# The first batch's expert routing in the third and fourth quad of the second batch's attention, its 48 scatters singly in quads five to eight

## The chip, the cores and the metric

The kernel runs on one core of a Trainium2 chip. The metric is the device time of one execution in microseconds (us); lower is better. Five engines work side by side, each through a queue of its own: TensorE (PE, with its weight loads as PEld), VectorE (DVE), ScalarE (ACT), GpSimd (POOL) and SyncE (SP), which issues most of the DMAs. GpSimd issues the indirect ones.

## The reference

Two batches of 1024 tokens with 256 channels in float32 go through four blocks, each followed by a residual sum and a layer norm:

```
x = layernorm(x + attention0(x))   # 16 heads, polynomial attention of degree 4, causal
x = layernorm(x + experts0(x))     # 2 experts, each token to one
x = layernorm(x + attention1(x))   # 32 heads of 8, softmax, causal
x = layernorm(x + experts1(x))     # 32 experts, each token to 6, and a shared one
```

The change concerns the routing of the last block, for the first batch:

```
scores = sigmoid(x @ gate_w)                       # 32 per token
topk_w, topk_i = top_k(scores, 6)
topk_w = topk_w / (sum(topk_w) + 1e-20)
routed = einsum('tef,efd,te->td', silu(x@wg)*(x@wu), wd, combine(topk_i, topk_w))
```

## The kernel before

One planner (`walk`) lays out all the work in one order by hand; each engine then runs its part of that order strictly in program order and waits on semaphores where another engine's result is needed. `Ring` objects hand out buffers and PSUM banks: `pairs` are two slots of two banks in the second attention, `singles` three single banks.

The second attention treats the heads of a batch in eight "quads" of four heads (`quads` = 8, G = 0 to 15 over both batches). Each quad has ten steps of scores, exponential and weighing, in two halves, numbered 0 to 9 over both chunks of queries. Beside them run the row maxima of the next quad (TensorE into single banks, VectorE reduces them, line 2848 and 2851), the copy of the maxima into the query rows by GpSimd (`cut_max`, line 354 and 3381, at places 0 and 2.8), the cut of the rows of the quad after next by GpSimd (`cut(G + 2)`, place 3.5, not in the last two quads), their transposes (`turn`, 7.2), and the normalization of the quad before (2.5). Further work is put between the steps as a list of (place, function), sorted by place; `during_second(b, quad)` returns such a list for a quad. The first quads of batch 1 also hold batch 0's last output projection and its norms (the first chunk's in quad 0, the second's in quad 1), the last one batch 1's first output projection and norm.

The routing of part 0 (all eight token tiles of the first batch; `PARTS`) is a chain:
- `turn` x4 and `logits`: TensorE transposes and 32 small matmuls, ScalarE copies and the exponential of the sigmoid (quad 4, places 0.5 to 5.3);
- `scores` = `shares`, `best`, `others`: VectorE makes the scores, the top eight, and takes the six out (quad 6, places 4.6, 6.6, 8.6);
- `pick`, `rank`, `slots`: VectorE again, with two matmuls for the rank, finds each token's six row numbers `where` (quad 7, places 0.1, 0.4, 2.6). `rank` takes a single bank and gives it back at its last step;
- `scatter`: GpSimd sends each of the eight tiles' rows (128 rows of 320 numbers) to `many_x` in DRAM once per chosen expert, 8 x 6 = 48 indirect DMAs of 128 rows (quad 7, all at place 2.7, in groups of four; line 3451);
- `experts`: which expert each of the first sorted tiles belongs to (quad 7, place 5).

Quad 7 further brings the shared expert's weights and two parts of the sparse experts' (SyncE, 2.3), does a first piece of the shared expert (6.4) and turns the first tiles of part 1 (9.4). Behind it, `amid_last` and `plan_sparse` route parts 1 and 2 (the halves of the second batch), with 24 scatters each, and then the sorted tiles go in pairs through their experts. The loads of the first pairs wait for the first batch's 48 scatters (`bring_pair`), and so does the first addition of the shared expert (`shared_add`).

Of the kernel before, what the change touches and what calls it, by code (L numbers as in the profile page):

```python
# [42 lines left out]
PARTS = ((0, 0, TILES), (1, 0, HALF), (1, HALF, HALF))  # L43

# [312 lines left out]
def build_program(nc, ins, out):  # L357
    ctx = ExitStack()
    with ctx:
# [113 lines left out]
        def walk(work_of):  # L473
# [1103 lines left out]
            def plan_many_route(part, dst, free):  # L1577
# [72 lines left out]
                def scatter(first):  # L1650
                    for i in range(first, first + 4):
                        scattered[b].event("many", i)
                    do("many_scatter", part=part, first=first)
# [3 lines left out]
                            scatter=[lambda i=i: scatter(i) for i in range(t0 * TOP_K, (t0 + n) * TOP_K, 4)])  # L1657
# [12 lines left out]
            def during_second(b, quad):  # L1670
# [3 lines left out]
                if b == 0 or quad < 2:  # L1674
                    return []
# [10 lines left out]
                if quad == 4:  # L1686
                    first = (latest["PE"],)
                    second_route.append(plan_many_route(0, M.x_turned[0], lambda: first))
                    parts = [lambda part=part: part(take, give) for part in (*second_route[0]["turn"], second_route[0]["logits"])]
                    return [(0.5 + 1.2 * n, part) for n, part in enumerate(parts)]  # L1690
                if quad == 6:
# [5 lines left out]
                    shares, best, others = second_route[0]["scores"]  # L1697
                    return [(1, bring_early), (4.6, shares), (6.6, best), (8.6, others)]
                if quad < 7:
                    return []  # L1700
# [28 lines left out]
                route = second_route[0]  # L1729
                places = [(0.1, route["pick"]), (0.4, lambda: route["rank"](take_single, give_single)), (2.6, route["slots"])]  # L1730
                places += [(2.7, part) for part in route["scatter"]]
                places += [(2.3, bring), (5, lambda: route["experts"](take_single, give_single)), (6.4, first_shared)]
# [1555 lines left out]
        def _(pool):  # L3288
# [155 lines left out]
            def many_scatter(part, first):  # L3444
# [4 lines left out]
                for i in range(first, first + 4):  # L3449
                    t, k = i // TOP_K, i % TOP_K  # L3450
                    pool.indirect_dma_start(many_x, bass.IndirectOffsetOnAxis(M.where[:, b, t, k:k + 1], 0),  # L3451
                                            rows[:, b * TILES + t, :], None).then_inc(scattered[b].by("many", i), DMA)
# [90 lines left out]
```

## Time and profile before

| | us |
|---|---|
| median of 3 runs (lowest, highest) | 1727.93 (1718.87, 1732.18) |
| the profiled execution | 1729.0 |
| its span, first to last instruction | 1727.2 |
| TensorE busy | 1369.7 |
| VectorE busy | 1066.5 |
| ScalarE busy | 845.2 |
| GpSimd busy | 547.8 |

Times inside the span are us from its start. The mean granted TensorE clock is 0.864 of full speed. Busy times of different engines overlap, and the share of the span is an average over stages that have different limits. In the timelines a row gives start, duration, engine, line, operation, output and input, and in brackets the engine's idle time before it with what ended it; "remote" and "issue" mean that the profile shows nothing that was waited for.

### The profile page before, as it was taken

How to read it: one execution, taken by the hardware profiler on the slowest of the kernel's cores; microseconds unless marked ns; L12 is line 12 of the kernel's file. 1: busy time of each engine (PE TensorE's matmuls, PEld its weight loads, DVE VectorE, ACT ScalarE, POOL GpSimd, SP SyncE). 2: the span in 40 equal slices, each digit the busy share in tenths (PEclk: the TensorE clock that was granted, in tenths of full speed). 3: DMA queues.
4: the chain of work that ended last, by engine and by line, in shares of the span. 5: the costliest groups of instructions: out<-in, count | busy, mean ns of one | idle time of the engine just before them, and what ended most of it. 6: DMA issues, size and time to landing. Idle time of an engine off the chain costs nothing.

```text
span 1727.2 us, 29168 instructions
## 1 busy us (share of the span) xinstructions
PE 1369.7 (79%) x10928; PEld 890.0 (52%) x10928; DVE 1066.5 (62%) x2783; ACT 845.2 (49%) x1232; POOL 547.8 (32%) x666
## 2 busy tenths in 40 slices
PE   6466746786799997899988989899981755988986
PEld 4233433353678775444445444445431433878875
DVE  7755696658443547788766767787860351544566
ACT  2577626766433342376753656676741310544451
POOL 6466254446110103101100110101127055455551
PEclk9588976888899998599988898899985577999998
DMA  2590000002201100000000000000133052555775
GB/s 84 198 354 28 1 1 1 1 10 98 83 31 44 40 20 25 1 2 2 2 2 1 2 1 1 2 2 2 63 121 130 34 205 105 166 168 176 226 230 225
DMA packets 69088, 124.50 MB, mean 72 GB/s; under 512 B 7318, under 2 KB 55126, under 8 KB 67928
## 3 DMA queue, kind: packets, MB, share of 16 engines
q1 hardware_dynamic: 56664, 85.92, 15.3%
q0 software_dynamic: 12288, 36.72, 5.8%
q8 instruction: 91, 1.49, 0.4%
q14 instruction: 45, 0.37, 0.1%
HBM read 60.22 MB, written 62.39 MB: 71 GB/s over the span
## 4 chain that ended last, share of the span: by engine, by line
PE 47%; DVE 29%; ACT 8%; issue 6%; POOL 4%; another core or an unknown queue 3%; DMA 2%; SPq 0%; POOLq 0%; ACTq 0%; DVEq 0%
PE psum L2174 8%; DVE psum L2848 8%; PE psum L2291 7%; PE psum L2479 5%; PE psum L2386 5%; PE psum L2263 5%; DVE probs L2868 4%; PE psum L349 3%; ACT probs L2592 3%; PE psum L2407 3%; PE psum L2502 3%; PE psum L2234 3%; DVE neg_max L2851 2%; PE psum L2195 2%
## 5 line engine op out<-in xcount | busy, mean ns | idle before, releaser
L2592 ACT ACTIVATE probs<-psum 128x1024 f32<-128x1024 f32 (+1 forms) x480 | 438.6, 942 | 231.2 <-PE psum L2278 118.5
L2848 DVE CUSTOM_DVE_ANT_0 psum<-psum,stage 128x512 f32<-128x512 f32 (+3 forms) x512 | 287.0, 619 | 73.1 <-PE psum L2234 72.9
L2263 PE MATMUL psum<-qt,kt 32*128 32x512 f32 (+6 forms) x1152 | 251.1, 465 | 59.4 <-ACT probs L2592 21.5
L2234 PE MATMUL psum<-kt,qt 32*128 32x512 f32 (+3 forms) x768 | 216.7, 461 | 25.8 <-DVE neg_max L2848 16.7
L2263 PEld LDWEIGHTS psum<-qt,kt 32*128 32x128 f32 (+1 forms) x1152 | 111.9, 203 | 228.8 <-issue 102.2
L2868 DVE TENSOR_TENSOR probs<-probs 128x1024 f32<-128x1024 f32 (+1 forms) x136 | 168.4, 1286 | 83.6 <-ACT probs L2592 83.1
L2291 PE MATMUL psum<-probs,v 128*32 128x256 f32 (+3 forms) x2048 | 181.6, 456 | 1.9 <-POOL probs L3389 1.9
L354 POOL TENSOR_SCALAR q_rows<-neg_max 128x16 fp32r<-128x16 f32 x32 | 7.1, 221 | 515.9 <-DVE neg_max L2858 345.0
L3458 POOL DMA_INDIRECT results<-sp_y,sp_row x128 | 125.6, 981 | 115.9 <-ACT sp_y L2651 62.4
L2234 PEld LDWEIGHTS psum<-kt,qt 32*128 32x128 f32 x768 | 102.9, 198 | 57.6 <-DVE neg_max L2848 36.3
L2851 DVE TENSOR_REDUCE neg_max<-psum 128x1 f32<-128x256 f32 (+3 forms) x256 | 111.3, 483 | 19.9 <-PE psum L2234 19.4
L3451 POOL DMA_INDIRECT many_x<-rows,where x96 | 92.5, 963 | 95.6 <-DVE where L3042 54.5
L2174 PE MATMUL psum<-ident,q_rows 128*128 128x128 f32 x384 | 67.2, 317 | 60.7 <-ACT k_rows L2521 40.0
L3389 POOL TENSOR_SCALAR_AFFINE_SELECT probs<-probs 128x512 f32<-128x512 f32 x64 | 61.2, 968 | 133.6 <-DVE probs L2868 132.5
L2291 PE MATMUL psum<-probs,stage 128*32 128x256 f32 (+2 forms) x1280 | 103.5, 414 | 0.0
L2386 PE MATMUL psum<-sp_w,sp_xt 128*128 x512 | 96.0, 330 | 2.5 <-issue 1.2
L2174 PEld LDWEIGHTS psum<-ident,q_rows 128*128 128x128 f32 x384 | 48.2, 160 | 85.6 <-DVE q_rows L2825 49.8
L2386 PEld LDWEIGHTS psum<-sp_w,sp_xt 128*128 128x128 f32 x512 | 86.4, 192 | 11.1 <-issue 8.0
L2291 PEld LDWEIGHTS psum<-probs,v 128*32 128x32 f32 x2048 | 53.2, 117 | 50.6 <-issue 37.6
L3124 DVE TENSOR_TENSOR sp_hid<-psum,sp_silu 128x192 f32<-128x192 f32 x64 | 22.8, 356 | 91.1 <-ACT sp_silu L2642 77.1
L2174 PE MATMUL psum<-ident,k_rows 128*128 128x128 f32 x256 | 46.3, 336 | 32.9 <-POOL k_rows L354 24.7
L2848 DVE DVE_READ_ACCUMULATOR2_ANT neg_max<- 128x1 f32 x512 | 71.5, 140 | 0.0
(331 smaller groups left out, 2700.9 us busy)
## 6 DMA issues: line engine op xcount, KB each, us to landing
many_x<-blank SPq DMA_DIRECT2D x2, 10240.0 KB, 50.3
sp_xs<-many_x SPq DMA_DIRECT2D x64, 320.0 KB
sp_w<-in_sparse SPq DMA_DIRECT2D x8, 1280.0 KB, 6.9
x_turned<-results SPq DMA_DIRECT2D x8, 768.0 KB
sp_back<-results SPq DMA_DIRECT2D x8, 768.0 KB, 9.1
sorted_x<-blank SPq DMA_DIRECT2D x2, 1152.0 KB, 7.5
sorted_y<-y SPq DMA_DIRECT2D x18, 128.0 KB, 1.7
rows<-in_x SPq DMA_DIRECT2D x4, 512.0 KB, 7.5
```

Source lines behind the costliest of these rows:

```text
L2174: inst = pe.transpose(dst[:, i * P:(i + 1) * P], tile, ident[:])
L2234: scored_max[i] = pe.matmul(psum[:, base:base + (k1 - k0) * P], A.qt[rows, q_slot, tile * P:(tile + 1) * P], A.kt[rows, k_slot, k0 * P:k1 ...
L2263: inst = pe.matmul(psum[:, base - early:base + QCH - q0], A.kt[rows, k_slot, key * P:(key + 1) * P], A.qt[rows, q_slot, c * QCH + q0 - ear ...
L2291: inst = pe.matmul(psum[32 * h:32 * h + 32, bank + q0:bank + q1], A.v_of(b)[:, key, col:col + 32], A.probs[:, slot, h, at:at + q1 - q0], s ...
L2386: inst = pe.matmul(psum[:, at:at + GATED], M.xt[:, x_slot, n * CH + k * P:n * CH + (k + 1) * P], M.w[:, bass.ds(which[2 * p + n], 1), k * ...
L2479: inst = pe.matmul(dst, a[:, x_slot, k, cols], S.parts[name, half][:, e, k, part, :].rearrange("p a n -> p (a n)"), start=k == 0 and a is ...
L2592: act.activation(dst, view, ACT.Exp if A.softmax else ACT.Square).then_inc(exped.by(A.layer, b, quad, c, step, h0), 1)
L2848: inst = dve.tensor_tensor_reduce(src, src, causal_bf[:, (4 - cols) * P:4 * P], -1.0, -MASKED, ALU.add, ALU.min, dst)
L2851: inst = dve.tensor_reduce(dst, src, X_AXIS, ALU.max, negate=True)
L2868: dve.tensor_tensor(dst, dst, dst, ALU.mult).then_inc(raised.by(A.layer, b, quad, c, step, h0), 1)
L3451: pool.indirect_dma_start(many_x, bass.IndirectOffsetOnAxis(M.where[:, b, t, k:k + 1], 0), rows[:, b * TILES + t, :], None).then_inc(scatt ...
L3458: pool.indirect_dma_start(results, bass.IndirectOffsetOnAxis(M.row[:, row_slot, n:n + 1], 0), M.y[:, y_slot, n * CH:(n + 1) * CH], None).t ...
```

## The change

The same instructions run with the same data. Their places are new: turn and logits in quad 2 instead of 4; shares, best and others in quad 3 (places 1, 2.2, 3.4) instead of 6; pick, rank and slots in quad 3 (4.6, 6.4, 8.6) instead of 7, the rank with one of the two `pairs` slots instead of a single bank; and the 48 scatters one by one, spread evenly over quads 4 to 7 (13, 12, 12 and 11, every 0.8125 places, up to place 9 of quad 7), instead of all at place 2.7 of quad 7. `experts` stays where it was. Parts 1 and 2 keep their places; their scatters are planned one by one too, directly after each other as before.

```diff
+ROUTED_FROM, SCATTERED_IN = 2, (4.0, 7.9)
...
-                def scatter(first):
-                    for i in range(first, first + 4):
-                        scattered[b].event("many", i)
-                    do("many_scatter", part=part, first=first)
+                def scatter(i):
+                    scattered[b].event("many", i)
+                    do("many_scatter", part=part, i=i)
...
-                if b == 0 or quad < 2:
+                if b == 0 or quad < ROUTED_FROM:
                     return []
...
-                if quad == 4:
+                work = []
+                if quad == ROUTED_FROM:
                     first = (latest["PE"],)
                     second_route.append(plan_many_route(0, M.x_turned[0], lambda: first))
                     parts = [lambda part=part: part(take, give) for part in (*second_route[0]["turn"], second_route[0]["logits"])]
                     return [(0.5 + 1.2 * n, part) for n, part in enumerate(parts)]
+                route = second_route[0]
+                if quad == ROUTED_FROM + 1:
+                    work += [(at, part) for at, part in zip((1, 2.2, 3.4), route["scores"])]
+                    work += [(4.6, route["pick"]), (6.4, lambda: route["rank"](take, give)), (8.6, route["slots"])]
+                for n, part in enumerate(route["scatter"]):
+                    at = SCATTERED_IN[0] + n // 1 * 1 * (SCATTERED_IN[1] - SCATTERED_IN[0]) / len(route["scatter"])
+                    if int(at) == quad:
+                        work.append((10 * (at - quad), part))
                 if quad == 6:
...
-                    shares, best, others = second_route[0]["scores"]
-                    return [(1, bring_early), (4.6, shares), (6.6, best), (8.6, others)]
+                    work.append((1, bring_early))
                 if quad < 7:
-                    return []
+                    return work
...
-                route = second_route[0]
-                places = [(0.1, route["pick"]), (0.4, lambda: route["rank"](take_single, give_single)), (2.6, route["slots"])]
-                places += [(2.7, part) for part in route["scatter"]]
-                places += [(2.3, bring), (5, lambda: route["experts"](take_single, give_single)), (6.4, first_shared)]
+                places = work + [(2.3, bring), (5, lambda: route["experts"](take_single, give_single)), (6.4, first_shared)]
                 return places + [(9.4, lambda: turn_third(0)), (9.7, lambda: turn_third(2))]
...
-                for i in range(first, first + 4):
-                    t, k = i // TOP_K, i % TOP_K
-                    pool.indirect_dma_start(many_x, bass.IndirectOffsetOnAxis(M.where[:, b, t, k:k + 1], 0),
-                                            rows[:, b * TILES + t, :], None).then_inc(scattered[b].by("many", i), DMA)
+                t, k = i // TOP_K, i % TOP_K
+                pool.indirect_dma_start(many_x, bass.IndirectOffsetOnAxis(M.where[:, b, t, k:k + 1], 0),
+                                        rows[:, b * TILES + t, :], None).then_inc(scattered[b].by("many", i), DMA)
```

## Rows read from the trace of the kernel before

**Rows 1.** The page: each engine's busy time; the last chain by engine.
```profile
PE 1369.7 (79%) x10928; PEld 890.0 (52%) x10928; DVE 1066.5 (62%) x2783; ACT 845.2 (49%) x1232; POOL 547.8 (32%) x666
...
PE 47%; DVE 29%; ACT 8%; issue 6%; POOL 4%; another core or an unknown queue 3%; DMA 2%; SPq 0%; POOLq 0%; ACTq 0%; DVEq 0%
```

**Rows 2.** Busy times by quad: PE, PEld, DVE, ACT, POOL, clock, DMA.
```profile
1018.20:1066.30 48.10, 41.99 (x424) 22.48 (x416) 30.89 (x100) 26.46 (x31) 4.16 (x12) 0.79 0.01 1
1066.30:1105.20 38.90, 33.60 (x392) 16.35 (x384) 28.88 (x98) 25.31 (x30) 4.13 (x11) 0.82 0.01 1
1105.20:1135.86 30.66, 29.08 (x392) 14.95 (x384) 25.25 (x84) 22.19 (x27) 4.15 (x11) 1.00 0.01 2
1135.86:1166.50 30.64, 29.08 (x392) 14.97 (x384) 25.20 (x84) 22.17 (x27) 4.16 (x11) 1.00 0.01 2
1166.50:1204.65 38.15, 36.40 (x440) 20.04 (x432) 25.55 (x84) 24.85 (x32) 4.16 (x12) 0.91 0.01 2
1235.58:1266.00 30.42, 27.55 (x370) 13.22 (x366) 28.85 (x111) 20.25 (x25) 0.91 (x5) 1.00 0.24 88
1266.00:1364.50 98.50, 49.74 (x362) 25.13 (x358) 20.73 (x69) 27.86 (x32) 46.87 (x50) 0.61 0.31 113
1364.50:1384.50 20.00, 18.61 (x92) 12.42 (x93) 12.76 (x52) 5.05 (x6) 0.00 (x0) 0.63 0.30 113
```

**Rows 3.** GpSimd's timeline: maxima copies, the cut's end, first and last scatter.
```profile
1135.86 0.22 POOL L354 TENSOR_SCALAR q_rows<-neg_max 128x16 fp32r<-128x16 f32 x1 [16.44 <-DVE neg_max L2858]
...
1145.71 0.22 POOL L354 TENSOR_SCALAR q_rows<-neg_max 128x16 fp32r<-128x16 f32 x1 [9.31 <-DVE neg_max L2848]
...
1149.67 0.41 POOL L354 TENSOR_SCALAR k_rows<-qk 128x256 fp32r<-128x256 f32 x1
...
1279.53 1.07 POOL L3451 DMA_INDIRECT many_x<-rows,where  x1 [12.81 <-DVE passed L3085]
...
1339.12 0.96 POOL L3451 DMA_INDIRECT many_x<-rows,where  x1 [0.30 <-issue]
```

**Rows 4.** The chain from 1266 to 1365 us, by line.
```profile
by line: issue 37.7%; another core or an unknown queue 12.1%; PE psum L2291 8.8%; PE psum L349 8.6%; PE psum L2263 7.7%; PE psum L2174 3.3%; PE psum L2278 2.1%; ACT probs L2592 2.1%; PE psum L2314 1.8%; DVE rows L2913 1.4%; ACT L2612 1.3%; 
```

**Rows 5.** Busy times as in rows 2, ten us of Q7.
```profile
1310.00:1320.00 10.00, 2.05 (x5) 1.34 (x5) 0.00 (x0) 0.00 (x0) 7.69 (x8) 0.50 0.36 131
```

**Rows 6.** ScalarE's timeline in Q7; in brackets the idle time before.
```profile
1331.62 0.59 ACT L2659 ACTIVATE s_silu<-psum 96x512 f32<-96x512 f32 x1 [25.68 <-remote]
```

**Rows 7.** VectorE's timeline: pick's first, a normalization's first, slots' last.
```profile
1265.75 0.42 DVE L2952 TENSOR_TENSOR mask<-rest,score 128x256 bf16<-128x256 f32 x1
...
1274.74 0.36 DVE L2877 RECIPROCAL o_rcp<-psum 128x32 f32<-128x32 f32 x1
...
1278.51 0.19 DVE L3042 TENSOR_SCALAR where<-best 128x48 int32<-128x48 f32 x1
```

**Rows 8.** Busy times as in rows 2, behind the norm in Q1.
```profile
1082.00:1084.00 2.00, 0.20 (x2) 0.21 (x3) 2.00 (x8) 1.99 (x3) 0.00 (x0) 0.58 0.00 0
```

**Rows 9.** First layer: its 16 scatters, the last of eight, two copies.
```profile
L3418 POOL DMA_INDIRECT sorted_x<-rows,where x16: 957/963/2016, 382.1 to 517.1; - x16
...
517.09 0.96 POOL L3418 DMA_INDIRECT sorted_x<-rows,where  x1 [0.30 <-issue]
...
509.71 0.60 ACT L2521 ACTIVATE ht_hi<-psum 128x512 fp32r<-128x512 f32 x1 [1.21 <-PE psum L2174]
...
518.85 0.60 ACT L2521 ACTIVATE ht_hi<-psum 128x512 fp32r<-128x512 f32 x1 [4.58 <-remote]
```

**Rows 10.** The sparse stage: its scatters (min/median/max ns), its busy times.
```profile
L3458 POOL DMA_INDIRECT results<-sp_y,sp_row x128: 954/961/1544, 1478.7 to 1695.3; - x128
...
1471.00:1690.00 219.00, 192.90 (x1142) 174.03 (x1142) 116.84 (x423) 106.85 (x254) 120.91 (x124) 0.96 0.63 196
```

**Rows 11.** GpSimd's last scatter of batch 1, and VectorE's timeline there.
```profile
1453.82 0.96 POOL L3451 DMA_INDIRECT many_x<-rows,where  x1 [0.30 <-issue]
...
1457.87 1.23 DVE L3146 TENSOR_TENSOR sp_seed<-psum,rows 128x1024 f32<-128x1024 f32 x1 [19.14 <-remote]
```

More of the change, by code:

```diff
@@ L1648, in experts @@
                     do("many_which", part=part, at=at, free=banks_free)
-                def scatter(first):
-                    for i in range(first, first + 4):
-                        scattered[b].event("many", i)
-                    do("many_scatter", part=part, first=first)
+                def scatter(i):
+                    scattered[b].event("many", i)
+                    do("many_scatter", part=part, i=i)
                 return dict(turn=[lambda take, give, t=t: turn(t, take, give) for t in range(t0, t0 + n, 2)], logits=logits,
                             score=score, scores=(shares, best, others), pick=pick, rank=rank, slots=slots, go_on=go_on, experts=experts,
-                            scatter=[lambda i=i: scatter(i) for i in range(t0 * TOP_K, (t0 + n) * TOP_K, 4)])
+                            scatter=[lambda i=i: scatter(i) for i in range(t0 * TOP_K, (t0 + n) * TOP_K)])
             def bring_experts(n, free):
@@ L3442, in many_setup, with many_scatter @@
                 pool.memset(restart[:, :, 0:1], 0.0).then_inc(pool_set.by("many", ml), 1)
-            def many_scatter(part, first):
+            def many_scatter(part, i):
                 b = PARTS[part][0]
```

## The prediction

> **What bounds the kernel now.** I began with the page: TensorE is busy 79% of the span and the chain of work that ended last runs through it for only 47%, VectorE 29% [rows 1]. An average over stages says nothing here, so the next view was the table of busy times cut at the starts of the quads of the second batch's attention. I call them Q0 to Q7 (the title's "third quad" is Q2). I found the cuts in GpSimd's timeline: the copy of the second half of the row maxima (line 354) opens each quad [rows 3]. The reader should see [rows 2]: Q2 and Q3 take 30.7 us each at full granted clock (1.00, the 2.4 GHz level) with TensorE busy 29.1; Q4, which now holds the eight-token-tile turn and the router's logits, 38.2; Q6, with three of VectorE's routing steps, 30.4; and Q7, which holds the rest of the routing and all 48 scatters, 98.5 us up to the next logits, with TensorE busy only 49.7 at a mean clock of 0.61.
>
> So Q7 is the place. Its chain says what the time is: 37.7% "issue" and 12.1% "another core or an unknown queue", that is 49 of 99 us in which the next instruction of an engine had nothing visible to wait for [rows 4]. These stretches lie inside GpSimd's 48 scatters, which run back to back, one each 1.27 us, from 1279.5 to 1340.1 [rows 3]. In that time TensorE gets through five matmuls in 10 us and the DMA engines are only 0.36 busy [rows 5], while ScalarE stands 25.7 us before a silu whose inputs were ready [rows 6]. What exactly is held up the trace doesn't show. It does show that it ends with the run of scatters. The later runs (24 and 24 scatters for the two halves of batch 1) do the same: VectorE stands 19.1 us and goes on at 1457.9, 3 us behind the last scatter [rows 11]. Nothing of the change touches these two.
>
> **The change part by part.** The sum is made against the profiled execution's own 1729.0 us (span 1727.2 and 1.8 around it); the median of the three runs, 1727.9, is 1.1 below.
>
> (a) Turn and logits from Q4 to Q2. Q4 is 7.5 us longer than Q2 and Q3 [rows 2]; the same instructions meet the same kind of quad. Q4 falls to 30.7, Q2 rises to 38.2: 0 net. The second batch is not concerned, and the first batch's rows are normed by the end of Q1.
>
> (b) VectorE's routing from Q6 and Q7 into Q3. Q6 has VectorE busy 28.85, Q2 25.25, so the first three steps are 3.6 us; pick, rank and slots fill VectorE from 1265.75 to 1278.70, less some 0.8 for a normalization of two instructions between them: 12.2 [rows 2, 7]. Q3 gets 15.8 us more on an engine that is busy 25.2 of its 30.6 us. Lower end: it never idles, 25.2 + 15.8 = 41.0, so +10.4. Upper end: the row maxima that are queued behind each block leave TensorE without free banks, it idles, and its clock falls. The norm in Q1 is the row for that: Q1 takes 38.9 us, 8.2 more than Q2, of which 4.5 are TensorE's higher busy time (33.6 against 29.1) at the lower clock, and 3.7 the hole itself [rows 2, 8]. Pick, rank and slots are three such blocks; the rank moreover holds one of only two pairs of PSUM banks (it took a single bank in Q7) until its last step. Holes of about 2.5, 4.5 and 2.5, plus the lower clock (0.50, 1.2 GHz) over the last half of the quad (half as much again as in Q1, so 7), and 5 carried into Q4 give +21.5. I take +16, the middle: at the lower clock the next hole shrinks, for VectorE then has room.
>
> (c) What leaves Q6 and Q7. Q6 loses 3.6 us of VectorE time, though it is no longer than Q3 today: between 0 and 3.6, I take 1.3. In Q7 the routing block delays the normalization, which VectorE begins at 1274.74 [rows 7], by about 2 us; that is in (e).
>
> (d) The scatters in Q4 to Q7. GpSimd has 4.2 us of work per quad [rows 2], and 12 scatters add 12 x 1.27 = 15.2: it has room. But nothing spaces them: an indirect DMA whose indices are there is issued as soon as GpSimd reaches it, so they bunch between its waits. In program order a quad now has about three behind the quad's first maxima copy, one behind the second copy (+9.9 us), and eight behind the cut of the rows (+14.2 us) [rows 3]. Q6 has no cut and again eight in a run, Q7 eleven. Who is queued behind: the next quad's maxima copy, which is due 5 us after the run ends (8 x 1.27 = 10.1 us, from +15.5 to +25.6 of 30.7), and the cut, 1.3 us later, which stands at place 3.5 of the quad's ten and is turned at 7.2. A run of eight exists in the trace of before: the second batch's scatters in the first layer's experts, eight at 1.27 us each, the last issued by 518.05 [rows 9]. TensorE goes on beside it, but ScalarE's copy at 518.85, right behind its end, comes after 4.58 us idle where the same copy elsewhere waits 1.21: 3.4 us late [rows 9]. The other bound is the sparse stage, where 124 such scatters, in twos, cost TensorE little: busy 192.9 of 219 us [rows 10]. Per run of eight 0 to 3.4 us, and up to 4.5 more if the clock falls for it. I take 3.4, as attention waits on ScalarE closely: 3 x 3.4 = +10.2 in Q4 to Q6. The eleven of Q7 last 3.8 us longer: 3.4 + about 2.6 = 6.
>
> (e) Q7 without the long run. Today 98.5 us. Removing the 49 us of chain that are stall leaves 49.5. The 2 us of (c) and a higher clock take off some of the rest (TensorE's 49.7 busy us at a clock of 0.61 would be some 33 to 36 at 1.0), but the chain over the output projection, the norm and the table loads stays, and Q0 and Q1 show that such steps pull the clock down (0.79 and 0.82) [rows 2]. 47 us, from 41 to 55. With the 6 of (d), 53: 45.5 us less.
>
> (f) Behind Q7: the 20.0 us before the next scatters ran at a clock of 0.63 with TensorE busy 18.6 [rows 2]. If it comes in at a higher clock, 0 to 4 us less; the VectorE work in it doesn't shrink. I take 1.5. The runs of 24 stay as they are. The weights brought in Q6 and Q7 keep their places on SyncE's queue, and nothing waits for them early.
>
> Sum: 16 - 1.3 + 10.2 - 45.5 - 1.5 = -22.1, so 1706.9 in the profile's terms and 1706 against the median.
>
> **A rule weighed.** GpSimd's scatters now run beside VectorE, which was idle for most of the long run. Of the scatters in the sparse stage, where VectorE is busy 116.8 of 219 us, the median is 961 ns and the worst 1544 ns; of the 16 in the first layer one took 2016 ns [rows 9, 10]. By the Trainium skill (SBUF — State Buffer, "A bandwidth-pool intuition that's wrong (but worth ruling out)"), a GpSimd DMA of some 620 ns took some 3100 ns beside a VectorE copy that locks their shared port, because descriptors can't be written. That speaks against this change. By that page's figure, as an estimate, a quad's 12 scatters would take GpSimd 37 us and more of its 31. The trace disagrees in its medians, and its worst case stays a third under that; no row shows a scatter beside this attention's row maxima.
>
> **The rivals.**
> A. Short runs cost nothing. For: the sparse stage [rows 10]; TensorE ran beside the run of eight. Against: the late copy [rows 9]. Then 10.2 and 6 fall away: 1690.
> B. Q3 piles up. As in (b) at its upper end, +21.5, and each run of eight drops the clock once (+4.5 in two of three quads): 1706 + 5.5 + 9 = 1720. For: Q1, where 3.6 us of VectorE work cost 8.2.
> C. Slower: a scatter costs its stall wherever it is put, the time only moves into denser quads. Priced by 49 / 48 = 1.03 us each: 37 of them in Q4 to Q6 are 38, plus 4.5 in each of three quads for the clock, 13.5; Q7 becomes 47 + 11.3 = 58.3 instead of 98.5. 1729.0 + 16 - 1.3 + 38 + 13.5 - 40.2 - 1.5 = 1753.5, so 1752. It decides from 0.8 us a scatter on: without any interference I am at 1690.7, and 48 x 0.8 is what separates that from 1729. My own value is 16.2 / 48 = 0.34. Against it: two at a time cost nearly nothing.
> D. The change doesn't do what it says: the stall of Q7 isn't of the scatters but of what else is there (weights on their way in, the table loads, the projection), and stays. 1727.9 + 16 + 10.2 - 1.3 - 2 = 1751, less if it shrinks in part; 1740 to 1751. For: the DMA engines are 0.36 busy [rows 5], so the scatters don't fill them. The Trainium skill (DMA: Bandwidth & Descriptors, "Queues, rings and completion order") says that each DMA engine takes turns between its queues, packet by packet, so by that page the scatters' traffic would hold no other queue up for tens of us. Against: three runs, and in each the stall ends with it [rows 3, 11].
> E. GpSimd becomes late, because a scatter beside VectorE is slow. It decides where a scatter takes more than (30.7 - 4.2) / 12 = 2.2 us, against 0.96 in the median, 1.54 at worst in the sparse stage and 2.02 at worst of the 16 in the first layer [rows 2, 9, 10]; then the maxima copies come late in each of Q4 to Q6. Priced at half as long again as the worst, 3.0 us (0.8 over, 12 times, in three quads): 29 us more, 1735.
>
> **How the numbers follow.** Forecast 1706, chance 0.42, within some 10 us. A 0.22, B 0.17, C 0.10, D 0.06, E 0.03. A measurement of this kernel can tell about 1% from no change: 17.3 us, so the bounds are 1710.6 and 1745.2. Faster: three fifths of the forecast's case, all of A, a quarter of B: 0.52. Slower: most of C and half of D: 0.11. The rest 0.37. The range runs from 1684 (A with Q3 at its lower end of 10.4) to 1734, which takes in B and half of E; above it lie C and D with 0.16.
>
> **What would show it.** In the profile of the changed kernel: Q2 near 38 and Q4 near 31 plus its run; Q3 at 41 to 52 with holes of TensorE in front of VectorE's rank; the 48 scatters in runs of three, one and eight; ScalarE late by about 3 us at the end of each run of eight and no later; Q7 at 47 to 55 instead of 98.5, and its "issue" gone. Q7 still near 90 is D; Q4 to Q6 at 43 or more are C. I would be wrong in size if Q3 cost 25 or more, or if the stall began sooner in a run than the 7 us that the run of eight suggests.

## The result and the profile after

The changed kernel takes 1738.3 us in the median of 16 runs (1733.3 to 1745.9), the kernel before 1731.7 in 16 runs beside them: a ratio of 1.0053, 95% interval 1.0032 to 1.0073. So it is slower by half a per cent, where I forecast 1706, and 1684 to 1734. Its profiled execution has a span of 1732.0 us.

First the table by quad of the changed kernel, cut as in [rows 2]: Q2 to Q6, Q7 up to the next logits, and from there to the next scatters.

```profile
1106.94:1145.12 38.18, 36.40 (x440) 20.13 (x432) 25.54 (x84) 24.83 (x32) 4.13 (x12) 0.91 0.01 2
1145.12:1191.28 46.16, 34.41 (x386) 17.78 (x382) 39.92 (x149) 22.23 (x26) 5.20 (x12) 0.84 0.02 5
1191.28:1236.02 44.74, 37.33 (x400) 18.86 (x395) 25.83 (x84) 22.82 (x27) 15.83 (x23) 0.75 0.12 45
1236.02:1276.38 40.36, 35.46 (x392) 18.52 (x384) 25.77 (x84) 22.39 (x27) 15.82 (x23) 0.79 0.14 50
1276.38:1318.74 42.36, 34.86 (x374) 15.70 (x366) 25.92 (x83) 20.93 (x25) 12.52 (x16) 0.72 0.30 110
1318.74:1371.67 52.93, 37.20 (x360) 19.23 (x356) 9.74 (x31) 27.94 (x32) 11.03 (x13) 0.84 0.26 96
1371.67:1389.53 17.86, 16.49 (x92) 10.76 (x93) 12.76 (x52) 5.06 (x6) 0.00 (x0) 0.71 0.34 126
```

Against [rows 2]: Q2 is 7.5 us longer, Q3 15.5, Q4 to Q6 together 28.0 (127.5 for 99.5), Q7 45.6 shorter, and the piece behind it 2.1 shorter. With the 7.5 that left Q4, the quads with scatters are 35.5 us over their old length. The rest of the span differs by +1.5: +1.7 ahead of Q2 and -0.2 behind the table. Everything is where I put it but the cost of the scatters in Q4 to Q6.

Now inside Q5. GpSimd's timeline of the changed kernel: the run of three, the first and the last of the run of eight, the next maxima copy.

```profile
1236.83 1.01 POOL L3455 DMA_INDIRECT many_x<-rows,where  x1 [0.28 <-POOL q_rows L3386]
...
1254.54 1.02 POOL L3455 DMA_INDIRECT many_x<-rows,where  x1 [0.28 <-POOL k_rows L355]
...
1263.45 0.96 POOL L3455 DMA_INDIRECT many_x<-rows,where  x1 [0.30 <-issue]
1276.38 0.21 POOL L355 TENSOR_SCALAR q_rows<-neg_max 128x16 fp32r<-128x16 f32 x1 [11.97 <-DVE neg_max L2863]
```

And the busy times of the same kernel in pieces of 2 us beside the run of eight (columns as in rows 2), with ScalarE's timeline at the end of the two runs.

```profile
1256.00:1258.00 2.00, 2.00 (x24) 0.69 (x22) 0.12 (x1) 1.91 (x3) 1.70 (x2) 1.00 0.45 164
1258.00:1260.00 2.00, 1.49 (x16) 0.53 (x12) 1.18 (x3) 1.39 (x2) 1.39 (x3) 1.00 0.29 108
1260.00:1262.00 2.00, 1.13 (x12) 0.35 (x11) 0.23 (x2) 0.00 (x0) 1.57 (x2) 0.88 0.38 138
1262.00:1264.00 2.00, 0.07 (x1) 0.07 (x1) 0.76 (x2) 0.91 (x1) 1.51 (x2) 0.50 0.38 141
1264.00:1266.00 2.00, 2.00 (x18) 0.75 (x19) 0.76 (x2) 0.11 (x1) 0.41 (x1) 0.50 0.29 105
```

```profile
1241.10 1.94 ACT L2597 ACTIVATE probs<-psum 128x1024 f32<-128x1024 f32 x2 [2.65 <-remote]
...
1263.09 1.02 ACT L2597 ACTIVATE probs<-psum 128x1024 f32<-128x1024 f32 x1 [3.27 <-remote]
```

TensorE goes on at full rate for the first 3.5 us of the run of eight, then thins out from 24 to 16 to 12 to one matmul in 2 us. ScalarE stands 3.3 us, as I had read in [rows 9]. But the run of three does it too (2.65 us, from 1.6 us behind its start), and behind both the clock is granted at 0.50 (1.2 GHz) for 6 to 8 us: from 1242 to 1250 behind the three, from 1262 to 1268 behind the eight. GpSimd itself is in time: it waits 12.0 us for VectorE before the next maxima copy.

### The profile page after: what moved, and what is told of

It is laid out like the page before. It is cut to its first block, busy times and chain, and to the rows that moved or that the text cites. A ratio compares the mean times of both kernels' runs of the same rounds, so it can differ in the third digit from the quotient of the medians.

```text
span 1732.0 us, 29161 instructions
## 1 busy us (share of the span) xinstructions
PE 1385.6 (80%) x10928; PEld 897.7 (52%) x10928; DVE 1066.7 (62%) x2783; ACT 847.2 (49%) x1232; POOL 546.1 (32%) x666
## 4 chain that ended last, share of the span: by engine, by line
PE 48%; DVE 28%; ACT 8%; issue 6%; POOL 4%; another core or an unknown queue 4%; DMA 2%; SPq 0%; POOLq 0%; DVEq 0%; ACTq 0%
PE psum L2179 8%; PE psum L2296 7%; DVE psum L2853 7%; PE psum L2484 5%; PE psum L2268 5%; DVE probs L2873 4%; PE psum L2391 4%; ACT probs L2597 3%; PE psum L2239 3%; PE psum L2507 3%; PE psum L2412 3%; PE psum L350 3%; DVE neg_max L2856 2%; PE psum L2200 2%
## 5 line engine op out<-in xcount | busy, mean ns | idle before, releaser
L2268 PE MATMUL psum<-qt,kt 32*128 32x512 f32 (+6 forms) x1152 | 255.8, 473 | 61.6 <-ACT probs L2597 29.4
L2239 PE MATMUL psum<-kt,qt 32*128 32x512 f32 (+3 forms) x768 | 222.7, 476 | 43.4 <-DVE neg_max L2853 31.8
L2179 PE MATMUL psum<-ident,q_rows 128*128 128x128 f32 x384 | 71.8, 333 | 60.5 <-ACT k_rows L2526 37.7
L2296 PE MATMUL psum<-probs,stage 128*32 128x256 f32 (+2 forms) x1280 | 109.0, 434 | 1.7 <-ACT o_cols L2526 1.7
L2179 PEld LDWEIGHTS psum<-ident,q_rows 128*128 128x128 f32 x384 | 51.5, 168 | 87.2 <-DVE q_rows L2830 47.6
L2296 PEld LDWEIGHTS psum<-probs,v 128*32 128x32 f32 x2048 | 53.2, 117 | 51.5 <-issue 38.0
L2656 ACT ACTIVATE sp_y<-psum,sp_chosen 128x256 f32<-128x256 f32 x128 | 53.9, 475 | 36.3 <-PE psum L2412 20.5
## 6 DMA issues: line engine op xcount, KB each, us to landing
sp_w<-in_sparse SPq DMA_DIRECT2D x8, 1280.0 KB, 7.9
```

The lines of the kernel that those rows point to most:

```text
L2179: inst = pe.transpose(dst[:, i * P:(i + 1) * P], tile, ident[:])
L2239: scored_max[i] = pe.matmul(psum[:, base:base + (k1 - k0) * P], A.qt[rows, q_slot, tile * P:(tile + 1) * P], A.kt[rows, k_slot, k0 * P:k1 ...
L2268: inst = pe.matmul(psum[:, base - early:base + QCH - q0], A.kt[rows, k_slot, key * P:(key + 1) * P], A.qt[rows, q_slot, c * QCH + q0 - ear ...
L2296: inst = pe.matmul(psum[32 * h:32 * h + 32, bank + q0:bank + q1], A.v_of(b)[:, key, col:col + 32], A.probs[:, slot, h, at:at + q1 - q0], s ...
```

## The experiments

My theory after the result: what costs is the length of a run of scatters, each of which stops TensorE, VectorE and ScalarE until it ends and pulls the clock down behind it. The main rivals: each scatter costs the same wherever it stands (C), VectorE's routing in Q3 has an after-effect, or GpSimd is late. In the tables "Q4 to Q6" is cut at the same maxima copies as above.

**Only the routing moved.** Edit of the changed kernel, and its expectation:

```
                 for n, part in enumerate(route["scatter"]):
...
-                    if int(at) == quad:
-                        work.append((10 * (at - quad), part))
+                    if quad == 7:
+                        work.append((2.7, part))
```

> The changed kernel with VectorE's routing in Q3 as in the change, but all 48 scatters back at their old place, place 2.7 of Q7, in one run. If the excess of the changed kernel in Q4 to Q6 (44.7, 40.4 and 42.4 us against some 31) is the scatters', then Q3 stays at 46, Q4 to Q6 fall to 30 to 32 each, and Q7 up to the next logits is about as long as before, some 96 us (98.5 less the 2 us of routing in it): in all 1732 + 15.5 - 4 = 1742 to 1746. Rival (the routing's own after-effect, a clock or buffers that don't recover behind Q3): Q4 to Q6 stay at 38 or more and the time is 1765 or more.

1750.5 us, 1.0091 of the kernel before (1.0054 to 1.0128). Its Q3, Q4 to Q6, and Q7 up to the next logits:

```profile
1146.37:1192.62 46.25, 34.51 (x386) 17.82 (x382) 39.98 (x149) 22.22 (x26) 4.15 (x11) 0.84 0.01 1
1192.62:1283.61 90.99, 86.49 (x1150) 43.28 (x1142) 75.70 (x249) 65.06 (x77) 9.20 (x27) 0.99 0.08 31
1283.61:1385.26 101.65, 46.22 (x360) 22.17 (x356) 10.12 (x31) 27.95 (x32) 46.63 (x50) 0.65 0.30 110
```

Q3's 15.5 us are the routing's, with no after-effect: Q4 to Q6 run at a clock of 0.99. So all of the 36.5 us between 91.0 and the changed kernel's 127.5 are the scatters'. The row for those 127.5, to be set against the middle one here:

```profile
1191.28:1318.74 127.46, 107.65 (x1150) 53.07 (x1145) 77.53 (x249) 66.15 (x77) 44.17 (x62) 0.75 0.19 68
```

The same 1150 matmuls keep TensorE busy for 107.7 us instead of 86.5: 21.2 us are the clock, and the other 15.3 are standing. One thing came out longer than I expected: Q7, with its routing gone, took 101.7 us and not 96. Its run of 48 began 1.1 us into the quad instead of 13.5 [rows 3], so that more of the quad's work was still to be done beside it; I ran nothing that shows this to be the reason, and the time lies above the 1742 to 1746 that I expected.

**The scatters spaced.** Before each of the first 48, GpSimd waits for the last TensorE step ahead of it in the order of work; in the second and third kernel their places are in addition drawn together by twos and fours.

```
-                do("many_scatter", part=part, i=i)
+                do("many_scatter", part=part, i=i, after=(latest["PE"],) if part == 0 else ())
...
+                for e in after:
+                    q.wait_ge(*e)
...
-   at = SCATTERED_IN[0] + n // 1 * 1 * (...)
+   at = SCATTERED_IN[0] + n // 4 * 4 * (...)     (fours only; // 2 * 2 for pairs)
```

> The changed kernel, but before each of the 48 scatters GpSimd waits for the last TensorE step that stands ahead of it in the order of work, so that they go out singly, 2 to 3 us apart. Theory 'run' (what costs is the length of a run, a scatter alone costs next to nothing): Q4 to Q6 at 31 to 33 us each, the time 1738 - 33 = 1702 to 1710. Rival 'each' (every scatter costs about 1 us wherever it stands, my case C): Q4 to Q6 stay at 40 to 45, the time 1735 to 1745. Rival 'late' (GpSimd, now waiting, brings the maxima copies late): Q4 to Q6 longer than 45, TensorE idle before them, 1750 or more.

> As the kernel with single scatters spaced, but in pairs, 5 us apart. Theory 'run': pairs cost little too, as in the sparse stage: Q4 to Q6 at 31 to 34, 1702 to 1712. Rival 'each': 1735 to 1745, as with single ones.

> As the kernel with single scatters spaced, but in fours, 10 us apart. In the changed kernel TensorE thins out from about the third scatter of a run (1238.8 and 1259 us in Q5). Theory 'run': a four costs 1 to 2 us and three fours stand in a quad: Q4 to Q6 at 34 to 37, 1712 to 1722, between pairs and eights. Rival 'each': as with single ones, 1735 to 1745.

| scatters in Q4 to Q6 | Q4 to Q6, us | time, us | ratio to before, 95% |
|---|---|---|---|
| none (routing only) | 91.0 | 1750.5 | 1.0091 (1.0054 to 1.0128) |
| single | 96.1 | 1695.3 | 0.9804 (0.9770 to 0.9837) |
| pairs | 97.7 | 1704.2 | 0.9865 (0.9836 to 0.9893) |
| fours | 114.6 | 1720.0 | 0.9942 (0.9912 to 0.9972) |
| as changed (three, one, eight; four, eight in Q6) | 127.5 | 1738.3 | 1.0053 (1.0032 to 1.0073) |

The order is that of the run lengths. The cut leaves out what falls ahead of it: the first scatters of each kernel stand at the end of Q3, which takes 47.3 us with single ones, 48.6 with pairs and 51.1 with fours, against 46.2 as changed. Two expectations were missed: the single ones' time (1695.3) is under its 1702 to 1710, and the fours cost 2.6 us each in the three quads instead of 1 to 2 (114.6 us for at most 111). The rows of the kernel with single scatters (Q4 to Q6, then Q7) and of the one with fours (Q4 to Q6):

```profile
1191.62:1287.67 96.05, 88.82 (x1138) 43.91 (x1134) 75.56 (x247) 64.44 (x77) 44.20 (x62) 0.96 0.25 92
1287.67:1331.20 43.53, 36.18 (x360) 18.75 (x356) 9.74 (x31) 27.57 (x32) 11.05 (x13) 0.90 0.33 117
```

```profile
1199.28:1313.83 114.55, 98.94 (x1121) 49.64 (x1121) 74.57 (x241) 64.23 (x75) 44.23 (x62) 0.84 0.21 76
```

GpSimd is as busy in each (44.2 us), the clock goes from 0.96 to 0.84 to 0.75 as the runs grow. C, as I had priced it, falls with the single ones: 36 scatters, most of them 2 to 3 us apart (two groups of four remain, where GpSimd caught up), cost 5.1 us together, 0.14 each. Its place was right. The spaced kernel also gives Q7 without interference: 43.5 us, so that the changed kernel's run of eleven there costs 9.4.

**What of a scatter it is.** Base is the kernel with only the routing moved. At the places that the changed kernel gives its scatters in Q4 to Q6 stand 37 idle operations: scatters of 32 rows instead of 128, scatters of rows of 256 bytes instead of 1280, groups of six small memsets, plain DMAs of the same rows without indices.

```
+            def beside(i):
+                t, k = i // TOP_K, i % TOP_K
+                pool.indirect_dma_start(aside_x, bass.IndirectOffsetOnAxis(M.where[0:32, 0, t, k:k + 1], 0),
+                                        rows[0:32, t, :], None).then_inc(aside.by(i), DMA)
   or           ... M.where[:, 0, t, k:k + 1] ... rows[:, t, 0:64] ...
   or           pool.dma_start(aside_x[i * P:(i + 1) * P, :], rows[:, t, :]).then_inc(aside.by(i), DMA)
   or           6 x: pool.memset(pace[:], 0.0).then_inc(paced.by(i, n), 1); q.wait_ge(paced, i, n)
```

> The kernel with only the routing moved (Q4 to Q6 together 91.0 us, the 48 scatters in one run in Q7), plus 37 idle scatters at the places that the changed kernel gives them in Q4 to Q6, each of 32 rows of 1280 bytes into a DRAM tensor that nothing reads. Full scatters of 128 rows stand there at 127.5 us in the changed kernel, 36.5 more. Theory 'descriptors' (what holds the engines up grows with the rows that a scatter writes): a quarter of the excess or less, Q4 to Q6 at 91 to 100 us, the issues shorter than 961 ns. Rival 'issue' (it is GpSimd's issuing of an indirect DMA, whatever its size): 120 us or more.

> The same with 37 idle scatters of all 128 rows, but of 256 bytes each instead of 1280: a fifth of the bytes, the same number of descriptors. Theory 'descriptors' and rival 'issue' both: the excess stays, Q4 to Q6 at 120 to 130 us. Rival 'bytes' (the traffic of the rows): Q4 to Q6 at 91 to 100 us.

> The kernel with only the routing moved (Q4 to Q6 together 91.0 us), with 37 groups of six small GpSimd memsets (0.93 us a group) at the places that the changed kernel gives its scatters in Q4 to Q6: GpSimd as busy as with the scatters, but nothing goes out as a DMA. Theory 'issue' (the engines are held up by GpSimd issuing DMAs): Q4 to Q6 at 91 to 94 us. Rival 'GpSimd busy' (the maxima copies and cuts queued behind it come late, or its port is shared): 110 us or more, as the 127.5 of the changed kernel.

> The same with 37 plain DMAs of GpSimd (no indices, the same 128 rows of 1280 bytes into consecutive DRAM rows that nothing reads) in place of the groups of memsets. Narrower or fewer rows changed nothing. Theory 'indirect' (it is the indirect DMA, whose descriptors are made at run time): Q4 to Q6 at 91 to 98 us. Rival 'any DMA of GpSimd': 115 us or more.

Q4 to Q6 of the four, in this order:

```profile
1192.71:1323.69 130.98, 109.60 (x1150) 53.42 (x1142) 77.53 (x249) 65.64 (x77) 40.62 (x62) 0.73 0.10 33
```

```profile
1193.52:1320.24 126.72, 106.72 (x1154) 52.34 (x1152) 77.61 (x249) 65.97 (x77) 44.10 (x62) 0.77 0.08 31
```

```profile
1192.34:1283.40 91.06, 86.56 (x1150) 43.35 (x1146) 75.81 (x249) 65.17 (x77) 31.98 (x243) 0.99 0.08 31
```

```profile
1186.72:1278.42 91.70, 87.36 (x1154) 43.62 (x1150) 75.82 (x249) 65.08 (x77) 28.88 (x62) 0.98 0.27 95
```

A quarter of the rows or a fifth of the bytes change next to nothing (131.0 and 126.7 for 127.5, DMA share 0.10 and 0.08 for 0.19). GpSimd's occupation is not it (91.1, with a group of memsets 0.93 us long where a scatter takes 0.96), and the plain DMAs, with the same bytes in less time (share 0.27), cost 0.7 us (91.7), though eight of them went out in one run of 4.3 us. A scatter run of about that length, the three in Q5, did stop ScalarE; a longer run of plain DMAs was not tried. What these four leave is the issuing of indirect DMAs close behind each other. My theory 'descriptors' was wrong and so was 'bytes'; 'issue' and 'indirect' together are what is left. Single runs of 1788.8, 1784.9, 1751.8 and 1749.5 us belong to them.

**A gap behind each scatter, nothing moved.** If that is so, the kernel before needs only a gap in its runs. Small memsets of GpSimd, each waiting for the one before, make it: six behind each of the first 48 scatters, three behind all 96, and one behind all 96.

```
                     pool.indirect_dma_start(many_x, ...).then_inc(scattered[b].by("many", i), DMA)
+                    for m in range(3):
+                        pool.memset(pace[:], 0.0).then_inc(paced.by(part, i, m), 1)
+                        q.wait_ge(paced, part, i, m)
```

> The kernel before, nothing moved; only behind each of the first 48 scatters in Q7 six small memsets of GpSimd (0.93 us), so that one goes out each 2.2 us instead of each 1.27, from 1279.5 to some 1384. Theory 'run' (the stall of Q7 is of scatters too close to each other): Q7 up to the next logits falls from 98.5 to 52 to 62 us, the next 24 scatters, for which GpSimd is free at 1384, go out where they did or little earlier (1384.5), and the stage behind gains through its stalls only: 1700 to 1722, and with the routing's 15.5 us in Q3 not paid. Rival 'what else is in Q7' (my case D): nothing changes, 1728 or more.

> The kernel before, with three small memsets (0.47 us) behind each of all 96 scatters: one goes out each 1.7 us, 48 in 83 us (to 1362) and 24 in 41 us each. Theory 'run' with a gap of 0.75 us being enough: Q7 at 52 to 62, the later runs without their stalls, 1675 to 1695. Rival 'gap too short' (it takes the 1.2 us of the kernels paced by six): part of the stalls stays, Q7 at 75 to 90, 1705 to 1730.

> The kernel before with one small memset (0.16 us) behind each of the 96 scatters: interval about 1.4 us, gap about 0.45. Theory 'gap, with a threshold between 0.3 and 0.73': either the full stall (1727 to 1735) or none (then 96 x 0.3 us less of scatters than with three memsets, 1670 to 1690). Rival 'share' (the engines get through in proportion to the free time between two issues): part of the stall, 1700 to 1722.

The ratios are to runs of the kernel before that were made beside each (medians 1734.1 and 1730.9 us).

| memsets behind each | interval, us | Q7 to the next logits, us | time, us | ratio to before, 95% |
|---|---|---|---|---|
| none (before) | 1.27 | 98.5 | 1731.7 | 1 |
| one, all 96 | 1.36 | 93.0 | 1718.0 | 0.9928 (0.9906 to 0.9951) |
| three, all 96 | 1.69 | 47.5 | 1696.8 | 0.9764 (0.9731 to 0.9797) |
| six, first 48 | 2.17 | 47.2 | 1737.5 | 1.0019 (1.0003 to 1.0035) |

The 49 us of stall in [rows 4] are gone at an interval of 1.69 us and nearly whole at 1.36. The same ten us as in [rows 5], of the kernel with one memset and of the one with three:

```profile
1310.00:1320.00 10.00, 0.38 (x1) 0.00 (x0) 0.14 (x1) 0.00 (x0) 7.98 (x15) 0.50 0.34 125
```

```profile
1310.00:1320.00 10.00, 6.29 (x48) 4.57 (x41) 1.56 (x5) 5.18 (x8) 7.82 (x23) 0.72 0.27 98
```

So in Q7 the effect has an edge between these two intervals, and TensorE doesn't get through in proportion. In total the one-memset kernel lands in the range of 'share' (1718.0), by 5.5 us in Q7 and the rest behind it, which a threshold alone doesn't give.

The stall doesn't begin with the run either. Two stretches of Q7 in the kernel before, whose run begins at 1279.5, and one in the kernel with one memset, whose run begins at 1280.0 (columns as in rows 2):

```profile
1280.00:1290.00 10.00, 7.95 (x60) 3.68 (x59) 1.33 (x7) 5.03 (x6) 7.56 (x9) 0.67 0.47 180
1290.00:1300.00 10.00, 5.41 (x23) 2.10 (x21) 0.00 (x0) 0.58 (x1) 7.56 (x9) 0.97 0.36 131
```

```profile
1290.00:1300.00 10.00, 10.00 (x54) 5.16 (x52) 1.91 (x2) 5.84 (x6) 8.05 (x15) 0.95 0.34 124
```

In the kernel before TensorE works until 1295.4, 15.9 us into the run, with no hole longer than 2.1 us (ScalarE stands from 1290.6 on); in the kernel with one memset it is busy without a break from 10 to 20 us into the run. I had read the stall as lasting as long as the run.

The kernel with six missed its expectation: 1737.5 instead of 1700 to 1722, though its Q7 was cured (47.2 us, where I expected 52 to 62, as for the one with three). VectorE's timeline in it shows where the time went:

```profile
1386.20 1.23 DVE L3150 TENSOR_TENSOR rows<-psum,rows 128x1024 f32<-128x1024 f32 x1 [45.34 <-issue]
```

This addition writes rows that the first 48 scatters read; in the code it waits for the last of them (`q.wait_ge(scattered[0], "many", TILES * TOP_K - 1)`), now at 1384. Behind it the two halves' scatters followed without a gap, 48 in a run. The stall in Q7 and the queue of scatters behind it are two different bounds, and I had counted only the first. With three memsets the same wait is 22.2 us.

**What is left after the stall.** Three kernels ask for it: the spaced one with six or with three memsets behind each of the later 48 scatters, and the three-memset one with routing and first scatters some 15 us earlier. A fourth tries to cheapen the routing's 15.5 us, spread over Q2, Q3 and Q4.

```
   spread over three quads:
-   (Q3) zip((1, 2.2, 3.4), route["scores"]), (4.6, pick), (6.4, rank), (8.6, slots)
+   (Q2) (7, shares), (9, best)   (Q3) (1, others), (5, pick)   (Q4) (1, rank), (6.4, slots); scatters from 5.0
   earlier, on the kernel before with three memsets:
-   (Q6) (4.6, shares), (6.6, best), (8.6, others)   (Q7) (0.1, pick), (0.4, rank), (2.6, slots), (2.7, all scatters)
+   (Q5) (4.6, shares), (6.6, best), (8.6, others)   (Q6) (1.1, pick), (3.6, rank), (6.6, slots), (7, four scatters)
+   (Q7) (0.1, the other 44)
```

> The kernel with the first 48 scatters spaced singly (1695.3 us), and behind each of the 48 scatters of the second batch's two halves six small memsets of GpSimd, one after the other, some 1.5 us, so that they too go out some 2.7 us apart instead of in two runs of 24 at 1.27 us. Each of these runs holds VectorE or TensorE up by 17 to 19 us. Theory 'run': of 2 x 18 us of stall most goes, less what GpSimd, now longer by 2 x 35 us, is late for the sparse stage (the last scatter some 30 us after its old time): 1675 to 1695. Rival 'pace is not enough' (it needs GpSimd idle, not merely busy elsewhere): 1710 or more, the stalls twice as long.

> The kernel with the first 48 scatters spaced singly over Q4 to Q7 (1695.3 us), and three small memsets (0.47 us) behind each of the later 48: intervals of 1.7 us instead of 1.27. Part 1's scatters then take 41 us from some 1351, part 2's from 1392 to 1433, and the first scatter of the sparse stage comes at some 1437 instead of 1448.7. Theory 'gap' (0.73 us between two is enough): 1681 to 1690. Rival 'queue' (the sparse stage waits for GpSimd's last scatter, not for the stalls): 1693 to 1700, as with six memsets, only less.

> The kernel with the 48 scatters spaced singly (1695.3 us), and VectorE's routing spread over the free time of three quads: the first two steps at the end of Q2, the third and pick in Q3, rank and slots in Q4, the scatters from Q5 on. Theory 'pile' (Q3's 15.5 us are VectorE's shortage in one quad, whose spare time is 5.4 us): Q3 at 31 to 34, Q4 at 34 to 38, so 8 to 11 us less in these two, and some 2 back for closer scatters: 1685 to 1691. Rival 'step' (each VectorE block costs TensorE a hole wherever it stands, as the 3.6 us in Q1 cost 8.2): the same 12 to 16 us, 1693 to 1700.

> The kernel before with all 96 scatters paced by three memsets (1696.8 us), the routing's first three steps moved from Q6 to Q5 (as cheap there), pick, rank and slots from Q7 to Q6, four scatters in Q6 and the other 44 from the start of Q7: the first 48 end some 17 us earlier, and VectorE's 22.2 us of waiting for the last of them before it adds to the same rows (1343.2 to 1365.4) mostly go. Theory 'queue': Q6 some 4 to 8 us longer for the three blocks, Q7's early part 2 to 3 shorter, then 10 to 17 us less: 1680 to 1692. Rival 'pile' (the blocks cost in Q6 what they did in Q3, 15.5 us): 1696 to 1705.

| kernel | time, us | ratio to before, 95% |
|---|---|---|
| spaced, later ones with six memsets | 1705.7 | 0.9872 (0.9834 to 0.9910) |
| spaced, later ones with three memsets | 1683.6 | 0.9737 (0.9692 to 0.9782) |
| spaced, routing spread over three quads | 1704.9 | 0.9850 (0.9794 to 0.9906) |
| three memsets, routing and scatters earlier | 1689.1 | 0.9761 (0.9718 to 0.9804) |

With six memsets VectorE and TensorE wait for nothing longer than 6.2 us between 1352 and 1457, so the stalls of the later runs are gone, and still the time was longer than without any (1695.3) and outside the expected 1675 to 1695: the queue ended late. GpSimd's first scatter of the sparse stage, with its idle time, in the spaced kernel, with six memsets and with three:

```profile
1448.69 0.96 POOL L3464 DMA_INDIRECT results<-sp_y,sp_row  x1 [23.25 <-ACT sp_y L2656]
```

```profile
1458.05 0.97 POOL L3471 DMA_INDIRECT results<-sp_y,sp_row  x1 [0.63 <-POOL pace L3464]
```

```profile
1435.65 0.97 POOL L3471 DMA_INDIRECT results<-sp_y,sp_row  x1 [0.63 <-POOL pace L3464]
```

In the first GpSimd waits 23 us for the stage, in the other two the stage has waited for GpSimd. Three memsets keep the queue short enough to win 11.7 us on the spaced kernel: 1683.6 us is the best of the study, 2.6% under the kernel before.

Spreading the routing brought nothing: 1704.9 us, above both expectations (1685 to 1691, 1693 to 1700), though with these four runs (1691.1 to 1706.2) it isn't clear of the spaced kernel's 1695.3 either. Its Q3, Q4 and Q5:

```profile
1147.48:1183.89 36.41, 33.04 (x392) 16.86 (x384) 29.84 (x109) 22.39 (x27) 4.12 (x11) 0.86 0.01 2
1183.89:1227.44 43.55, 34.95 (x398) 18.59 (x390) 33.84 (x115) 23.25 (x27) 5.21 (x13) 0.84 0.01 2
1227.44:1263.89 36.45, 31.22 (x384) 15.47 (x383) 25.29 (x84) 21.92 (x26) 19.66 (x27) 0.91 0.20 74
```

Q3 and Q4 take 80.0 us against 82.8 in the spaced kernel: 'step' comes nearer than 'pile', a block of VectorE work costs about itself or more wherever it stands between the maxima, though VectorE has 5.4 us to spare per quad. In the last kernel the same three blocks made Q6 48.1 us instead of 30.4, so 'pile' was right for that quad; the earlier end of the scatters gave it back, and the total is inside the range of 'queue'. But it gave no more than that: against the kernel with three memsets and nothing moved (0.9764) the ratio, 0.9761, is no better, so the 10 to 17 us that I expected from it didn't come.

## Why the prediction was wrong, by its steps

(a) Turn and logits: Q2 +7.5. The 7.5 in Q4 can't be seen apart in the changed kernel, but with only the routing moved Q4 to Q6 took 91.0 us, so it had left. Right.

(b) Routing in Q3: +16 forecast, +15.5 measured in the changed kernel and +15.6 with only the routing moved. Right, and rival B's pile to +21.5 didn't come; of the +5 carried into Q4 there is about 1 (31.8 us with only the routing moved).

(c) Q6 -1.3 forecast, -2.1 measured (28.3 against 30.4). Right.

(d) **This is the step that failed**: 3.4 us a run of eight, +10.2 in Q4 to Q6, where the scatters cost 36.5. Two mis-sized terms. The clock: I took none of the 4.5 us a run that I named as the upper end (13.5 for three runs), and it came to 21.2 us. The standing: 10.2 forecast, 15.3 measured, for I gave nothing to the runs of three, and the one in Q5 stops ScalarE for 2.65 us. I had taken both from one run of eight in another stage [rows 9], and had read off it that a run has 7 us before it costs. Beside the attention it has 3.5 us in Q5's run of eight and 1.6 in the run of three; why it had more in the first layer no run shows. The other bound was misread: the sparse stage's scatters don't stand in twos but in up to four at 1.27 us, as here, first and last of four:

```profile
1485.61 0.96 POOL L3458 DMA_INDIRECT results<-sp_y,sp_row  x1 [1.83 <-ACT sp_y L2651]
...
1489.41 0.96 POOL L3458 DMA_INDIRECT results<-sp_y,sp_row  x1 [0.30 <-issue]
```

Beside these TensorE is busy for all of the 5.5 us from 1485.5 to 1491.0, at a clock of 1.00, and for all of the 14.1 us from 1499.9 in which ten scatters go out. Fours that leave TensorE busy there cost 2.6 us each beside the attention, so what a run costs seems to depend on the stage as well; no experiment here takes that apart. Of the two signs that I named for being wrong in size, the second is the one that came: the stall began sooner than 7 us into a run. In Q7 the eleven cost 9.4 us (52.9 less 43.5), where 6 were forecast: the same error, covered there by (e).

(e) Q7: 53 forecast with the eleven scatters, 52.9 measured. Without them 47 forecast, 43.5 in the spaced kernel. The mechanism, that the 49 us of "issue" and unknown queue are the run's own, is shown from two sides: by spacing with the scatters moved, and by a gap with nothing moved (47.2 and 47.5 us).

(f) Behind Q7: -1.5 forecast, -2.1 measured.

The rivals. A is out. Of B the pile in Q3 didn't come, but its other half, a clock that falls for the runs, did, at 21.2 us instead of 9. **C** had the right place and sign (Q4 to Q6 at 43 or more was its mark; 44.7, 40.4 and 42.4 were measured, so one of three reached it), but not the mechanism: a scatter's price depends on its distance to the next, 0.14 us singly and 1.0 in these runs. Its own total of 1752 needed 51.5 us in the three quads. D is refuted: the stall left Q7, and goes with a gap alone. E is refuted: in the changed kernel the median scatter took 960 ns and the worst 1070:

```profile
L3455 POOL DMA_INDIRECT many_x<-rows,where x96: 956/960/1070, 1189.1 to 1462.8; - x96
```

Of the rule weighed (the Trainium skill, SBUF — State Buffer, "A bandwidth-pool intuition that's wrong (but worth ruling out)"): a GpSimd DMA slowed five times by VectorE's copies. By that row no scatter beside this attention's VectorE work took longer than 1070 ns, against a median of 960. What ran beside them is mostly reductions and scans of PSUM, not such copies, so the figure of the page is neither met nor refuted here. For D stood the rule of turns between queues (the Trainium skill, DMA: Bandwidth & Descriptors, "Queues, rings and completion order"): nothing here contradicts it. Plain DMAs of the same bytes cost 0.7 us, so the rows on their way are not what stalls.

With (d) at its measured 36.5 instead of 10.2 the sum of -22.1 becomes +4.2; the profiled spans differ by +4.8 and the medians by +6.6. By my own bounds for "no change" (1710.6 to 1745.2) the result falls into the case that had 0.37, though 16 runs of each tell it from no change; the chance of 0.11 for slower rested on C's rigid price. A rival "runs of three and eight cost their length, as the long one does" was missing between my own and C. That the time ended only 6.6 us over the kernel before is two large terms that nearly cancel, 45.6 us won in Q7 and 36.5 lost in Q4 to Q6 beside the 15.5 of Q3.

## What to carry to other kernels

When an operation is seen to stall others in a long run, its price depends on the distance between two of them and, it seems, on what runs beside them, and not on their number alone; before such a run is cut up and moved, measure how long a short one may be in the stage it goes to, and count the clock that it costs behind it, which here was more than the standing. A place in the order of work is not a time: GpSimd took the scatters as fast as it reached them, and only a wait or a filler kept them apart. The cheapest repair was not moving anything but a gap of 0.7 us in place, worth 2.4%; how wide it may be is set by whoever waits for the last of the queue.

## What the runs showed of the hardware

GpSimd's indirect DMAs, issued 1.27 us apart, slow TensorE, ScalarE and VectorE down, in the long run nearly to a halt. It doesn't begin at a fixed time: ScalarE stood 1.6 us into the run of three of Q5 in the changed kernel, TensorE thinned out 3.5 us into its run of eight and only 15.9 us into the run of 48 of the kernel before, and not at all beside the fours of the sparse stage that are named above. It is no full stop. TensorE's output projection in the kernel before gets a matmul off each 1.4 to 3.5 us from 1308.5 to 1345.6, which is 5.5 us beyond the last scatter (VectorE is back 2.8 us behind it); with three memsets behind each scatter the same products follow each other by 0.12 to 0.31 us (at a mean clock of 0.93 where the kernel before has 0.50). Rows of the one and of the other:

```profile
1316.21 0.37 PE L349 MATMUL psum<-wo_lo,xt 128*128 128x256 f32 x1 [1.73 <-issue]
1319.00 0.37 PE L349 MATMUL psum<-wo_hi,xt 128*128 128x256 f32 x1 [2.42 <-issue]
...
1345.61 0.37 PE L349 MATMUL psum<-wo_lo,xt 128*128 128x256 f32 x1 [1.04 <-issue]
```

```profile
1337.32 0.28 PE L349 MATMUL psum<-wo_lo,xt 128*128 128x256 f32 x1
1337.44 0.28 PE L349 MATMUL psum<-wo_hi,xt 128*128 128x256 f32 x1
```

The slow-down doesn't depend on rows (32 or 128) or bytes (256 or 1280 a row). In Q7 it is absent at 1.69 us apart and near full at 1.36. It was absent for plain DMAs of GpSimd 0.54 us apart, in runs of up to eight. What inside the chip it is stays open. The fetching of instructions doesn't look like it, though no experiment excludes it: the DMA view of the changed kernel has none in the run of eight and one page only when TensorE had long gone on again (it goes on at 1263.9, the page moves behind 1268), and in the kernel before no page moves between 1283 and 1343, while TensorE works on, busy until 1295 and then slowly. Two answers of the changed kernel, 1258 to 1266 and 1266 to 1276 us, each with its packets, MB and share by queue:

```profile
q0 software_dynamic: 288, 0.98, 33.5%
```

```profile
q8 instruction: 1, 0.02, 0.6%
```
